# A layer-norm, gated-scan and ternary feed-forward block on one core: x turned by VectorE and memory in place of TensorE

## The chip, the cores and the metric

One core of one Trainium2 chip runs the kernel. The metric is the device time of one execution in microseconds; the median of 3 runs stands for a kernel.

## The reference, cut to what matters

```python
xn = _layernorm(x, axis=-1)          # x is 16 x 1024 x 256, f32
# attention part, P = 128 and PR = 64
pre = xn @ W_toP;  U = einsum(xn, W_U);  Fg = sigmoid(xn @ W_F)
t = (U * W_V).sum(-1) + pre
lam = sigmoid(Fg @ W_lam);  u_in = t @ B_mat
s[n] = lam[n] * s[n - 1] + u_in[n]    # a scan over time
h = (t + s @ C_mat) @ W_fromP
# feed-forward part, hidden size 1024; tern(w) is -1, 0 or 1 times a scale of its row
r = max(xn @ tern(w_fc).T + gate * (xn @ v.T @ fast_b.T @ u.T), 0)
out = x + h + (r * r) @ tern(w_proj).T
```

All products are over the 256 features, so TensorE needs xn with features on partitions, while the norm needs tokens on partitions: x has to be turned between the two.

## The kernel before, in words

The 16384 tokens are cut into 32 tiles of 512. The weights are prepared once, ahead of the first tile. Then every engine has a `tile_steps(i, k)` of its own, which `run_tiles` writes out for tiles 0 to 3, loops over for the 24 tiles 4 to 27, and writes out again for tiles 28 to 31. Each `tile_steps` runs over the eight blocks h of the hidden layer, and places work of other kinds, for this tile and the next ones, between the blocks by conditions such as `if h == 2`. That order by hand is the schedule; the engines follow their own lists in order and wait on semaphores.

To keep f32 precision every operand of a product is split in two parts: a rounded one (names with `_h`, written by ScalarE or a VectorE cast) and what is left (names with `_l`, a VectorE subtraction).

What one tile does, for tile i, with the names and lines used below:

- *norm*: VectorE takes statistics (`moments`, L546, four instructions); GpSimd makes mean and variance (`moments_of`, L346 to L368), VectorE a first guess of the reciprocal root (`guess`, L551), GpSimd refines it by three Newton turns of four instructions each (L361 to L364), each waiting for the one before; VectorE writes xn (`norm`, L558, four instructions).
- *turn*: TensorE turns xn by eight 128x128 transposes into two PSUM banks (`turn_x`, L768). ScalarE copies them rounded (`xT_high`, L419, two), VectorE subtracts (`xT_low`, L564, two).
- *gate, uz and t products*: six matmuls of 512 columns each (`split3`, L755), in `gate_product`, `uz_product` and `t_product`. `gates` (ScalarE, L424 and L426) makes fg and fg_h, `fg_low` (GpSimd, L375) makes fg_l, then `decay_product` (L787, L788), `decay_low` and `decay` (ScalarE), `z_low`, `decay_sum` and `scan` (VectorE, L570, L580, L589 to L595), and `c_product` (TensorE, L797 and L798), which waits for the last part of the scan.
- *hidden(h)*: five matmuls of 512 columns (L818, L819) into one of two banks. ScalarE makes Relu and Square of it (`relu` L446, `square` L452); VectorE casts (`split_q`, L601) and subtracts (L603).
- *project(h)*: eight matmuls of 256 columns (L826), which TensorE runs two blocks later (LAG = 2), so that the first two blocks of a tile carry blocks 6 and 7 of the tile before.
- *end of a tile*: `from_product` (twelve matmuls, L807) opens the two y banks and so waits until `y_scaled` (VectorE, L609) has read those of the tile before; `add_residual` (VectorE, L619) adds x; SyncE stores the tile and loads another (L302, L306).

TensorE's order in a tile i of the loop: at every h first hidden(h); then after h = 0 `turn_x(i+1)`, after h = 2 the gate product, after h = 3 uz, after h = 4 decay, after h = 6 t, after h = 7 c, all for tile i+1; after h = 2 also `from_product(i)`; then project of the block two before.

SyncE waits for the residual of tile i-1, stores it, and loads tile i+3 into one of four x buffers. Both are one transfer of 512 KB.

Of the kernel before, what the change touches and what calls it, by code (L numbers as in the profile page):

```python
# [40 lines left out]
LAG = 2  # L41
QR = 4
# [12 lines left out]
def ring_dma(tile, slot, ring):  # L55

    return at(tile, 16 // ring, 16 - slot * 16 // ring)


def build(nc, x, W_toP, W_U, W_F, W_V, W_lam, B_mat, C_mat, W_fromP, fast_b, w_fc, w_proj, u, v, gate, out):  # L60
# [11 lines left out]
    x_t = x.rearrange("b t d -> (b t) d").rearrange("(n c p) d -> n p c d", c=CH, p=P)  # L72
    out_t = out.rearrange("b t d -> (b t) d").rearrange("(n c p) d -> n p c d", c=CH, p=P)

    with ExitStack() as ctx:
# [64 lines left out]
        xbuf = sb("xbuf", [P, UNROLL, CH, D])  # L140
# [9 lines left out]
        xn = sb("xn", [P, CH, D])  # L150
# [30 lines left out]
        x_loaded = [sem(f"x_loaded{n}") for n in range(UNROLL)]  # L181
# [31 lines left out]
        xn_done = sem("xn_done")  # L213
        xT_ready = sem("xT_ready")
# [21 lines left out]
        qh_done = sem("qh_done")  # L236
# [38 lines left out]

        def is_tile(i, n):
            return isinstance(i, int) and i == n
# [3 lines left out]
        def _(sp):  # L281
# [3 lines left out]
            sp.dma_start(xbuf[:, 0, :, :], x_t[0]).then_inc(x_loaded[0], 16)  # L285
# [8 lines left out]
            for n in range(1, UNROLL):  # L294
                sp.dma_start(xbuf[:, n, :, :], x_t[n]).then_inc(x_loaded[n], 16)

            def tile_steps(i, k):
                if is_tile(i, 0):
                    return

                sp.wait_ge(added, at(i, 2, 0))
                sp.dma_start(out_t[bass.ds(i - 1, 1)].rearrange("n p c d -> p (n c) d"),  # L302
                             obuf[:, (k - 1) % 2, :, :]).then_inc(stored[(k - 1) % 2], 16)
                if isinstance(i, int) and i + 3 >= NT:
                    return
                sp.dma_start(xbuf[:, (k + 3) % UNROLL, :, :],  # L306
                             x_t[bass.ds(i + 3, 1)].rearrange("n p c d -> p (n c) d")
                             ).then_inc(x_loaded[(k + 3) % UNROLL], 16)
# [12 lines left out]
        def _(pool):  # L321
# [49 lines left out]
            def fg_low(i):  # L371

                pool.wait_ge(fgh_done, at(i, 1, 1))
                pool.wait_ge(decay_ready, at(i, 1, 0))
                pool.tensor_tensor(fg_l[:, :], fg[:, :], fg_h[:, :], ALU.subtract).then_inc(fgl_done, 1)  # L375

# [7 lines left out]
            fg_low(0)  # L384
# [12 lines left out]
        def _(act):  # L397
# [17 lines left out]
            def xT_high(i, k):  # L415
                for half in range(KD):
                    act.wait_ge(xT_ready, at(i, KD, half + 1))
                    act.wait_ge(p_ready, at(i, H, -H))
                    act.activation(xT_h[:, k % 2, half, :], m_bank[half][:, :], ACT.Copy).then_inc(xTh_done, 1)  # L419
# [23 lines left out]
            def relu(i, h):  # L443
                act.wait_ge(p_ready, at(i, H, h + 1))
                act.wait_ge(q_done, at(i, H, h - 1))
                act.activation(r_buf[:, h % 2, :], p_bank[h % 2][:, :], ACT.Relu,  # L446
                               scale=s1[:, h:h + 1]).then_inc(r_done, 1)
# [58 lines left out]
            def tile_steps(i, k):  # L506
                last = is_tile(i, NT - 1)
                for h in range(H):
                    if h == 0 and not is_tile(i, 0):
                        t_high(i)  # L510
                    relu(i, h)
                    if h == 5 and not last:
                        decay(i + 1)
                    square(i, h)
                    if is_tile(i, 0) and h == 0:
                        second_layer_out()
                        t_high(0)
                    if last:
                        continue
                    if h == 0:  # L520
                        xT_high(i + 1, k + 1)
                    if h == 2:
                        gates(i + 1)
                    if h == 3:
                        z_high(i + 1, k + 1)
                    if h == 4:
                        decay_low(i + 1)
# [5 lines left out]
        def _(dve):  # L533
# [8 lines left out]
            def moments(i, k):  # L542
                dve.wait_ge(x_loaded[k % UNROLL], ring_dma(i, k % UNROLL, UNROLL))
                dve.wait_ge(var_done, at(i, 1, 0))
                for c in range(CH):
                    dve.bn_stats(stats[:, c, :], xbuf[:, k % UNROLL, c, :]).then_inc(bn_done, 1)  # L546
# [7 lines left out]
            def norm(i, k, chunks):  # L554
                dve.wait_ge(rstd_done, at(i, 1, 1))
                dve.wait_ge(xT_ready, at(i, KD, 0))
                for c in chunks:
                    dve.tensor_scalar(xn[:, c, :], xbuf[:, k % UNROLL, c, :], mean[:, c:c + 1],  # L558
                                      rstd[:, c:c + 1], ALU.subtract, ALU.mult).then_inc(xn_done, 1)

            def xT_low(i, k):
                for half in range(KD):
                    dve.wait_ge(xTh_done, at(i, KD, half + 1))
                    dve.tensor_tensor(xT_l[:, k % 2, half, :], m_bank[half][:, :], xT_h[:, k % 2, half, :],  # L564
# [49 lines left out]
            def add_residual(i, k):  # L614
                dve.wait_ge(stored[k % 2], at(i, 8, 16 - 8 * (k % 2) - 16))
                for j in range(2):
                    dve.wait_ge(y_done, at(i, 2, j + 1))
                    cs = slice(2 * j, 2 * j + 2)
                    dve.tensor_tensor(obuf[:, k % 2, cs, :], y_sb[:, cs, :], xbuf[:, k % UNROLL, cs, :],  # L619
# [71 lines left out]
            ins.then_inc(low_ready, 1)  # L691
            z_low(0, 0)
# [272 lines left out]
```

## Time and profile before

| what | value |
|---|---|
| median of 3 runs | 835.35 us (834.19 to 837.18) |
| the profiled execution | 834.0 us, its span 832.2 us |
| TensorE matmul, weight load | 802.6 us (96% of the span), 693.0 us (83%) |
| VectorE, ScalarE, GpSimd | 661.9 us (80%), 490.6 us (59%), 244.4 us (29%) |
| granted TensorE clock | 0.9 in the first slices, then 0.9 or more of full speed; 1.00 in every stretch from 50 to 800 us |
| data moved | 37.41 MB, 45 GB/s over the span |

Busy time is how long an engine had an instruction in it. Matmuls overlap, so one matmul's own duration (0.40 us for 512 columns) is longer than its share of TensorE's time: what counts is the step from the start of one to the start of the next. The chain of work that ended last is followed back from the last instruction, at each step to what released it. Names such as `xT_h` are tiles of the kernel; `bank` is PSUM.

### The profile page before, as it was taken

Reading aid. Unit: us, or ns where it says so; the run is one execution under the profiler, and the core shown is the slowest. Engines: PE = TensorE matmul, PEld = TensorE weight load, DVE = VectorE, ACT = ScalarE, POOL = GpSimd, SP = SyncE. Lnnn points to the kernel's source line nnn. Section 1 sums busy time; section 2 is a strip of 40 time slices with the busy share of each in tenths; the row PEclk is TensorE's granted clock in tenths of the full one; section 3 lists DMA queues with packets and bytes.
Section 4 is the critical chain, followed back from the end, with each engine's and each line's share of the span. In section 5 each row is a group of like instructions: output and inputs, shape, how many; then the busy total and the mean of one; then the engine's idle time right before and its main releaser. Section 6 shows DMA issues by size and latency. Waiting matters only on the chain.

```text
span 832.2 us, 15341 instructions
## 1 busy us (share of the span) xinstructions
PE 802.6 (96%) x4752; PEld 693.0 (83%) x4752; DVE 661.9 (80%) x1232; ACT 490.6 (59%) x808; POOL 244.4 (29%) x753
## 2 busy tenths in 40 slices
PE   2699999999999999999999999999999999999997
PEld 2588888888888888888888888888888888888876
DVE  4868878877887877888887788787788888788774
ACT  3555666565665556566566566555656655655663
POOL 4431223332223333222333322333322233332200
PEclk9989999999999999999999999999999999999999
DMA  8000111101111110111110111111011111011001
GB/s 268 2 1 1 52 51 51 52 3 51 52 51 50 50 30 20 50 50 50 50 50 12 39 50 50 50 50 38 12 50 50 50 50 50 21 31 51 26 26 52
DMA packets 37949, 37.41 MB, mean 45 GB/s; under 512 B 2704, under 2 KB 37280, under 8 KB 37920
## 3 DMA queue, kind: packets, MB, share of 16 engines
q1 hardware_dynamic: 36000, 36.51, 14.1%
q10 hardware_dynamic: 1920, 0.54, 0.4%
q8 instruction: 15, 0.25, 0.1%
q14 instruction: 14, 0.11, 0.0%
HBM read 20.27 MB, written 16.78 MB: 45 GB/s over the span
## 4 chain that ended last, share of the span: by engine, by line
PE 94%; DVE 2%; issue 2%; POOL 1%; ACT 0%; DMA 0%; DVEq 0%
PE bank L826 29%; PE bank L818 28%; PE bank L755 16%; PE bank L819 7%; PE bank L807 6%; PE bank L768 4%; PE bank L797 1%; PE bank L788 1%; PE bank L787 1%; PE bank L798 1%; DVE sign L659 0%; DVE xn L558 0%; PE bank L876 0%; DVE s_row_inv L713 0%; DVE y_sb L609 0%
## 5 line engine op out<-in xcount | busy, mean ns | idle before, releaser
L446 ACT ACTIVATE r_buf<-bank,s 128x512 f32<-128x512 f32 x256 | 176.4, 689 | 293.0 <-PE bank L819 293.0
L826 PE MATMUL bank<-tern,q_h 128*128 128x256 f32 x1024 | 254.6, 283 | 0.8 <-DVE q_l L603 0.8
L826 PE MATMUL bank<-tern,q_l 128*128 128x256 f32 x1024 | 250.8, 279 | 0.0
L601 DVE CAST q_h<-q_buf 128x512 fp32r<-128x512 f32 x256 | 130.3, 509 | 138.2 <-ACT q_buf L452 136.9
L818 PE MATMUL bank<-xT_h,tern 128*128 128x512 f32 x512 | 202.4, 395 | 0.5 <-ACT low_st L495 0.5
L818 PE MATMUL bank<-xT_l,tern 128*128 128x512 f32 x512 | 202.8, 396 | 0.0
L826 PEld LDWEIGHTS bank<-tern,q_h 128*128 128x128 f32 x1024 | 192.6, 188 | 9.8 <-DVE q_l L603 1.0
L826 PEld LDWEIGHTS bank<-tern,q_l 128*128 128x128 f32 x1024 | 192.5, 188 | 8.5
L603 DVE TENSOR_TENSOR q_l<-q_buf,q_h 128x512 fp32r<-128x512 f32 x256 | 179.2, 700 | 8.8
L375 POOL TENSOR_TENSOR fg_l<-fg,fg_h 128x512 fp32r<-128x512 f32 x32 | 41.6, 1301 | 457.0 <-ACT fg_h L426 457.0
L452 ACT ACTIVATE q_buf<-r_buf 128x512 f32<-128x512 f32 x256 | 161.3, 630 | 10.9
L818 PEld LDWEIGHTS bank<-xT_h,tern 128*128 128x128 f32 x512 | 96.5, 188 | 12.7 <-ACT low_st L495 0.9
L818 PEld LDWEIGHTS bank<-xT_l,tern 128*128 128x128 f32 x512 | 96.3, 188 | 11.4
L819 PE MATMUL bank<-z_st,low_st 128*128 128x512 f32 x256 | 100.9, 394 | 0.0
L819 PEld LDWEIGHTS bank<-z_st,low_st 128*128 128x128 f32 x256 | 48.2, 188 | 11.3
L546 DVE BATCH_NORM_STATS2 stats<-xbuf 128x6 f32<-128x256 f32 x128 | 44.6, 411 | 7.9 <-DMA xbuf<-L_attn_x 7.9
L558 DVE TENSOR_SCALAR xn<-xbuf,mean,rstd 128x256 f32<-128x256 f32 x128 | 44.1, 407 | 1.1 <-POOL rstd L364 1.1
L609 DVE TENSOR_TENSOR y_sb<-bank,s_row 128x512 f32<-128x512 f32 x64 | 41.0, 682 | 1.3 <-PE bank L826 1.3
L564 DVE TENSOR_TENSOR xT_l<-bank,xT_h 128x512 fp32r<-128x512 f32 x64 | 41.1, 682 | 1.1 <-ACT xT_h L419 1.1
L619 DVE TENSOR_TENSOR obuf<-y_sb,xbuf 128x512 f32<-128x512 f32 x64 | 41.1, 679 | 0.0
L361 POOL TENSOR_TENSOR newton<-rstd 128x4 f32<-128x4 f32 x96 | 27.7, 289 | 42.1 <-DVE rstd L551 37.0
L807 PE MATMUL bank<-wfrom_h,t_h 128*128 128x256 f32 x128 | 38.9, 304 | 1.2 <-DVE y_sb L609 1.2
(136 smaller groups left out, 1170.9 us busy)
## 6 DMA issues: line engine op xcount, KB each, us to landing
xbuf<-L_attn_x SPq DMA_DIRECT2D x32, 512.0 KB, 4.5
out<-obuf SPq DMA_DIRECT2D x31, 512.0 KB, 3.2
wfc_nat<-L_ffn_w_fc SPq DMA_DIRECT2D x1, 1024.0 KB, 11.8
wpj_nat<-L_ffn_w_proj SPq DMA_DIRECT2D x1, 1024.0 KB, 9.2
wu_nat<-L_attn_W_U SPq DMA_DIRECT2D x1, 512.0 KB, 8.6
out<-obuf SPq DMA_DIRECT2D x2, 256.0 KB, 2.2
wv_all<-L_attn_W_V ACTq DMA_DIRECT2D x1, 256.0 KB, 5.4
wtop_nat<-L_attn_W_toP ACTq DMA_DIRECT2D x1, 128.0 KB, 6.6
```

The costliest lines, as they stand in the source:

```text
L375: pool.tensor_tensor(fg_l[:, :], fg[:, :], fg_h[:, :], ALU.subtract).then_inc(fgl_done, 1)
L446: act.activation(r_buf[:, h % 2, :], p_bank[h % 2][:, :], ACT.Relu, scale=s1[:, h:h + 1]).then_inc(r_done, 1)
L452: act.activation(q_buf[:, h % QR, :], r_buf[:, h % 2, :], ACT.Square).then_inc(q_done, 1)
L546: dve.bn_stats(stats[:, c, :], xbuf[:, k % UNROLL, c, :]).then_inc(bn_done, 1)
L558: dve.tensor_scalar(xn[:, c, :], xbuf[:, k % UNROLL, c, :], mean[:, c:c + 1], rstd[:, c:c + 1], ALU.subtract, ALU.mult).then_inc(xn_done, 1)
L601: dve.tensor_copy(q_h[:, h % QR, :], q_buf[:, h % QR, :]).then_inc(qh_done, 1)
L603: dve.tensor_tensor(q_l[:, h % QR, :], q_buf[:, h % QR, :], q_h[:, h % QR, :], ALU.subtract).then_inc(ql_done, 1)
L755: ins = pe.matmul(dst, w, m, start=start and n == 0, stop=stop and n == 3 * len(parts) - 1)
L807: pe.matmul(dst, t[:, toks], w[:, :], start=(c % 2 == 0 and n == 0), stop=False, skip_group_check=True)
L818: pe.matmul(dst, tern1[:, kd, cols], m[:, k % 2, kd, :], start=(kd == 0 and m is xT_h), stop=False)
L819: pe.matmul(dst, low_st[:, cols], z_st[:, k % 2, :], start=False, stop=True).then_inc(p_ready, 1)
L826: ins = pe.matmul(dst, m[:, h % QR, c * P:(c + 1) * P], tern2[:, h, :], start=False, stop=(h == H - 1 and m is q_l), skip_group_check=True)
```

## The change

From tile 2 on TensorE no longer turns x. The norm writes xn in another order of columns; VectorE transposes its 32x32 blocks by one instruction over 128x1024 (`turn_blocks`) into `xblk`; SyncE writes `xblk` to a scratch tensor in memory by four transfers of 128 KB (32 partitions each, in pieces of 512 bytes), waits for all four, and reads it back by a fifth of 512 KB (pieces of 2 KB) into `xT`, features on partitions (`place_x`). ScalarE's `xT_high` and VectorE's `xT_low` then read `xT` in place of PSUM. Tiles 0 and 1 are still turned by TensorE.

So that the blocks come out in time order, x is loaded in a second layout by four transfers of 128 KB (`load_x`, two buffers) for the norm, and in the old layout by one of 512 KB (`xres`, two buffers) for the residual. Every transfer is on SyncE's queue. Per tile SyncE now issues: the store, the load of xres, four writes, the read back, four loads of x.

Other work is placed anew. GpSimd loses `fg_low` to VectorE. Of the eight casts of `split_q` ScalarE takes five (blocks 1, 3, 4, 5, 7) as a second Square from `r_buf`. On TensorE the uz product follows the gate product after h = 2, decay goes to h = 5, and t and c both go to the end of the tile, after project(5). On VectorE the order in a tile is now, each followed by `split_q(h)`: h = 0 moments(i+2), xT_low(i+1); h = 1 t_low(i), y_scaled(i-1), guess(i+2); h = 2 add_residual(i-1); h = 3 fg_low(i+1), norm(i+2); h = 4 turn_blocks(i+2); h = 5 z_low(i+1), decay_sum(i+1); h = 6 scan(i+1). On ScalarE xT_high(i+1) goes ahead of relu(1), decay_low(i+1) ahead of relu(5), decay(i+1) ahead of relu(6), z_high(i+1) behind square(4).

The diff, cut to its core:

```diff
+ACT_CASTS = (1, 3, 4, 5, 7)
+PUTS = 4 * 16
...
+    x_n = x.rearrange("b t d -> (b t) d").rearrange("(n a c s) d -> n a s c d", a=4, c=CH, s=32)
+    turned = nc.dram_tensor("turned", [2 * KD * 4, 32, 4, P], F32, kind="Internal").ap()
+    turned_out = turned.rearrange("(n k) r a f -> n a r k f", n=2)
+    turned_in = turned.rearrange("(n k b) r a f -> n (b r) k (a f)", n=2, k=KD)
...
-        xbuf = sb("xbuf", [P, UNROLL, CH, D])
+        xbuf = sb("xbuf", [P, 2, CH, D])
+        xres = sb("xres", [P, 2, CH, D])
+        xblk = sb("xblk", [P, KD * 4, P])
+        xT = sb("xT", [P, KD, TOK])
...
+            def load_x(i, slot):
+                for a in range(4):
+                    src = x_n[i, a] if isinstance(i, int) else x_n[bass.ds(i, 1), a].rearrange("n s c d -> s (n c) d")
+                    sp.dma_start(xbuf[32 * a:32 * a + 32, slot, :, :], src).then_inc(x_loaded[slot], 16)
...
-            sp.dma_start(xbuf[:, 0, :, :], x_t[0]).then_inc(x_loaded[0], 16)
+            load_x(0, 0)
...
+            def place_x(i, k):
+                sp.wait_ge(xTl_done, at(i, KD, 0))
+                sp.wait_ge(blk_done, at(i, 1, -1))
+                for a in range(4):
+                    sp.dma_start(turned_out[k % 2, a], xblk[32 * a:32 * a + 32, :, :]).then_inc(blk_put, 16)
+                sp.wait_ge(blk_put, at(i, PUTS, -PUTS))
+                sp.dma_start(xT[:, :, :], turned_in[k % 2]).then_inc(xT_moved, 16)
...
+                if not is_tile(i, 0):
+                    sp.wait_ge(added, at(i, 2, 0))
...
+                place_x(i + 2, k + 2)
...
+                load_x(i + 4, k % 2)
...
-                if not is_tile(i, NT - 1):
-                    fg_low(i + 1)
                 if not (isinstance(i, int) and i + 2 >= NT):
                     moments_of(i + 2)
...
+                    act.wait_ge(xT_moved, at(i, 16, -16))
                     act.wait_ge(p_ready, at(i, H, -H))
-                    act.activation(xT_h[:, k % 2, half, :], m_bank[half][:, :], ACT.Copy).then_inc(xTh_done, 1)
+                    act.activation(xT_h[:, k % 2, half, :], xT[:, half, :], ACT.Copy).then_inc(xTh_done, 1)
...
+                if h in ACT_CASTS:
+                    act.wait_ge(q_used, at(i, H, h + 1 - QR))
+                    act.activation(q_h[:, h % QR, :], r_buf[:, h % 2, :], ACT.Square).then_inc(qh_act_done, 1)
...
+            def turn_blocks(i):
+                dve.wait_ge(xn_done, at(i, CH, CH))
+                if not is_tile(i, 2):
+                    dve.wait_ge(blk_put, at(i, PUTS, -2 * PUTS))
+                dve.transpose(xblk[:, :, :].rearrange("p g f -> p (g f)"), xn[:, :]).then_inc(blk_done, 1)
...
-                dve.tensor_copy(q_h[:, h % QR, :], q_buf[:, h % QR, :]).then_inc(qh_done, 1)
-                dve.wait_ge(qh_done, at(i, H, h + 1))
+                if h in ACT_CASTS:
+                    dve.wait_ge(qh_act_done, casts(i, h, ACT_CASTS))
+                else:
+                    dve.tensor_copy(q_h[:, h % QR, :], q_buf[:, h % QR, :]).then_inc(qh_dve_done, 1)
...
             ins.then_inc(low_ready, 1)
+            fg_low(0)
             z_low(0, 0)
...
-                    if not last:
-                        if h == 0:
-                            turn_x(i + 1)
-                        if h == 2:
-                            gate_product(i + 1, k + 1)
-                        if h == 3:
-                            uz_product(i + 1, k + 1)
-                        if h == 4:
-                            decay_product(i + 1)
-                        if h == 6:
-                            t_product(i + 1, k + 1)
-                        if h == 7:
-                            c_product(i + 1)
+                    if first and h == 0:
+                        turn_x(1)
+                    if h == 2 and not last:
+                        gate_product(i + 1, k + 1)
+                    if h == 2 and not last:
+                        uz_product(i + 1, k + 1)
+                    if h == 5 and not last:
+                        decay_product(i + 1)
...
                         project(i - 1, h - LAG + H)
+                    if h == 7 and not last:
+                        t_product(i + 1, k + 1)
+                    if h == 7 and not last:
+                        c_product(i + 1)
```

## Rows read from the trace of the kernel before

**Rows 1.** The chain that ended last, from the page: share of the span by engine.

```profile
PE 94%; DVE 2%; issue 2%; POOL 1%; ACT 0%; DMA 0%; DVEq 0%
```

**Rows 2.** Busy time by stretch, one tile of the loop: us, then each engine, clock, DMA.

```profile
386.40:410.97 24.57, 24.57 (x148) 21.22 (x146) 20.06 (x38) 14.89 (x25) 7.50 (x23) 1.00 0.14 42
```

**Rows 3.** Timeline of that tile, TensorE and one ScalarE row: start, duration, instruction.

```profile
386.40 0.28 PE L826 MATMUL bank<-tern,q_h 128*128 128x256 f32 x1
...
387.34 0.39 PE L818 MATMUL bank<-xT_h,tern 128*128 128x512 f32 x1
...
388.51 1.04 PE L768 MATMUL bank<-ident,xn 128*128 128x128 f32 x8
...
388.79 0.69 ACT L446 ACTIVATE r_buf<-bank,s 128x512 f32<-128x512 f32 x1 [0.93 <-PE bank L819]
...
389.50 0.28 PE L826 MATMUL bank<-tern,q_l 128*128 128x256 f32 x1
...
394.75 0.40 PE L755 MATMUL bank<-xT_h,wf_l 128*128 128x512 f32 x1
...
395.27 0.28 PE L807 MATMUL bank<-wfrom_l,t_h 128*128 128x256 f32 x1
...
410.09 0.39 PE L819 MATMUL bank<-z_st,low_st 128*128 128x512 f32 x1
...
410.97 0.28 PE L826 MATMUL bank<-tern,q_h 128*128 128x256 f32 x1
```

**Rows 4.** Groups of instructions by line and form, whole span: count | busy us, mean ns.

```profile
L603 DVE TENSOR_TENSOR q_l<-q_buf,q_h 128x512 fp32r<-128x512 f32 x256 | 179.2, 700 | 8.8
...
L452 ACT ACTIVATE q_buf<-r_buf 128x512 f32<-128x512 f32 x256 | 161.3, 630 | 10.9
L601 DVE CAST q_h<-q_buf 128x512 fp32r<-128x512 f32 x256 | 130.3, 509 | 138.2 <-ACT q_buf L452 136.9
...
L589 DVE TENSOR_TENSOR_SCAN s_seq<-lam,s_seq,bank 64x512 f32<-64x512 f32 x16 | 20.3, 1266 | 0.0
...
L659 DVE SCALAR_TENSOR_TENSOR sign<-wpj_nat,s_half,sign 128x1024 f32<-128x1024 f32 x2 | 2.5, 1278 | 0.0
...
L652 DVE TENSOR_SCALAR sign<-wpj_nat,s_neg 128x1024 f32<-128x1024 f32 x2 | 1.4, 748 | 0.0
```

**Rows 5.** Timeline of VectorE at the end of the same tile.

```profile
410.84 0.69 DVE L603 TENSOR_TENSOR q_l<-q_buf,q_h 128x512 fp32r<-128x512 f32 x1
411.45 1.38 DVE L558 TENSOR_SCALAR xn<-xbuf,mean,rstd 128x256 f32<-128x256 f32 x4
412.74 0.42 DVE L601 CAST q_h<-q_buf 128x512 fp32r<-128x512 f32 x1
```

**Rows 6.** Timeline of GpSimd in the same tile: Newton steps with VectorE idle, then busy.

```profile
401.83 0.20 POOL L362 TENSOR_TENSOR newton<-newton,var_half 128x4 f32<-128x4 f32 x1
402.11 0.20 POOL L363 TENSOR_TENSOR newton<-newton,c_three_half 128x4 f32<-128x4 f32 x1
...
404.30 0.65 POOL L362 TENSOR_TENSOR newton<-newton,var_half 128x4 f32<-128x4 f32 x1
405.03 0.65 POOL L363 TENSOR_TENSOR newton<-newton,c_three_half 128x4 f32<-128x4 f32 x1
```

**Rows 7.** Timeline of SyncE's queue in the same tile.

```profile
406.99 0.39 SPq L302 DMA_DIRECT2D out<-obuf  x1
407.58 0.38 SPq L306 DMA_DIRECT2D xbuf<-L_attn_x  x1
```

**Rows 8.** DMA issues: count, KB each, median us from issue to landing.

```profile
xbuf<-L_attn_x SPq DMA_DIRECT2D x32, 512.0 KB, 4.5
out<-obuf SPq DMA_DIRECT2D x31, 512.0 KB, 3.2
...
out<-obuf SPq DMA_DIRECT2D x2, 256.0 KB, 2.2
```

**Rows 9.** The chain that ended last, in order of time, ahead of the first tile.

```profile
44.28 1.39 DVE xn L558 x4
```

More of the change, by code:

```diff
@@ L41 @@
 LAG = 2
+ACT_CASTS = (1, 3, 4, 5, 7)
+DVE_CASTS = tuple(n for n in range(8) if n not in ACT_CASTS)
+PUTS = 4 * 16
 QR = 4
@@ L52, in at, with ring_dma @@
     return max(value, 0) if isinstance(value, int) else value
-def ring_dma(tile, slot, ring):
-    return at(tile, 16 // ring, 16 - slot * 16 // ring)
+def ring_dma(tile, slot, ring, one):
+    return at(tile, one // ring, one - slot * one // ring)
 def build(nc, x, W_toP, W_U, W_F, W_V, W_lam, B_mat, C_mat, W_fromP, fast_b, w_fc, w_proj, u, v, gate, out):
@@ L274, in run_tiles, with turned_by_pe, in_time, first_xT @@
                 tile_steps(NT - UNROLL + k, k)
+        def turned_by_pe(i):
+            return isinstance(i, int) and i < 2
+        def in_time(row):
+            return row.rearrange("p (a c s) -> p c a s", a=4, c=CH)
+        def first_xT(half):
+            return m_bank[half][:, :].rearrange("p (c a s) -> p c a s", a=4, c=CH)
+        def casts(i, h, of):
+            return at(i, len(of), sum(n <= h for n in of))
         def is_tile(i, n):
@@ L719, in tile_steps @@
                         t_low(0)
-                        continue
-                    if h == 0:
+                    if h == 0 and two_more:
+                        moments(i + 2, k + 2)
+                    if h == 0 and not last:
+                        xT_low(i + 1, k + 1)
+                    if h == 1 and not first:
                         t_low(i)
-                    if h == 1 and not last:
-                        xT_low(i + 1, k + 1)
-                    if h == 2 and not is_tile(i, 0):
+                    if h == 1 and not first:
                         y_scaled(i - 1)
-                    if h == 2 and two_more:
-                        moments(i + 2, k + 2)
+                    if h == 1 and two_more:
+                        guess(i + 2)
+                    if h == 2 and not first:
+                        add_residual(i - 1, k - 1)
+                    if h == 3 and not last:
+                        fg_low(i + 1)
+                    if h == 3 and two_more:
+                        norm(i + 2, k + 2, range(CH))
                     if h == 4 and two_more:
-                        guess(i + 2)
-                    if h == 4 and not last:
+                        turn_blocks(i + 2)
+                    if h == 5 and not last:
                         z_low(i + 1, k + 1)
@@ L734, in tile_steps @@
                         decay_sum(i + 1)
-                    if h == 5 and not is_tile(i, 0):
-                        add_residual(i - 1, k - 1)
                     if h == 6 and not last:
                         scan(i + 1, k + 1)
-                    if h == 7 and two_more:
-                        norm(i + 2, k + 2, range(CH))
-                    split_q(i, h)
+                    if not (first and h == 0):
+                        split_q(i, h)
             run_tiles(dve, tile_steps)
```

122 lines of the change are left out of this document (75 added, 47 removed).

## The prediction

> **What bounds the kernel now.** I read the chain of waits first: TensorE holds 94% of it [rows 1]. Then the busy time of one tile of the loop: TensorE 24.57 of 24.57 us, VectorE 20.06, ScalarE 14.89 [rows 2]. So a tile costs what TensorE issues in order, and I take its timeline apart [rows 3]. Project's first matmul is at 386.40 and again at 410.97: 24.57 us a tile. Eight matmuls of project take 387.34 - 386.40 = 0.94 (0.117 each), five of hidden 388.51 - 387.34 = 1.17 (0.233 each). Three places are dearer than their matmuls:
> - the turn: it starts at 388.51 and project's second matmul is at 389.50. Without it that would be 0.12 later than 388.51, so it costs **0.87**;
> - from_product: from the last gate matmul (394.75) to the second of from_product (395.27) are 0.52, where 0.233 + 0.117 = 0.35 would do: **0.17**, the wait for y_scaled;
> - c_product: from the last hidden matmul (410.09) to the next project (410.97) are 0.88 for three steps of 0.233 = 0.70: **0.18**, the wait for the scan's last part.
> What is left, 24.57 - 0.87 - 0.35 = 23.35 us, are matmuls that the change keeps.
>
> **Removed.** The turn goes from tiles 2 to 31: 30 x 0.87 = 26.1 us, all of it on the path.
>
> **TensorE's two waits.** In the new order y_scaled stands a block earlier and from_product six matmuls later; c_product comes after project(5) and six t matmuls. I cost the waits at nothing if the schedule below holds: 24 loop tiles x 0.35 = 8.4 us gained. Bounds: 0 (they come back) and 30 x 0.35 = 10.5.
>
> **The new schedule of a tile**, by durations of before, t = 0 at the first matmul of hidden(0). TensorE without waits: hidden(0) ends at 1.17, the gate product starts at 5.39, from_product at 8.19, project(0) at 9.6, project(3) at 16.4, project(4) at 18.5, project(5) at 20.6, c_product at 22.9, the tile ends at 23.35.
> - Relu starts 0.28 after the next work's first matmul and takes 0.69 [rows 3]; Square takes 0.63 [rows 4]. So relu(0) runs 1.45 to 2.14 and square(0) to 2.8; xT_high at two more of 0.63 is done at 3.4 and 4.05; xT_low at two steps of 0.61 [rows 5] runs from 3.4 to 4.75. The gate product has 0.6 to spare.
> - VectorE goes on in order. A two-input step is 0.61, the four norm instructions 1.29 [rows 5], a cast 0.51 [rows 4]. Split_q(0) 1.12, t_low 0.61, y_scaled 1.22 (done at 7.7, from_product opens its second bank 0.7 after 8.19), guess 0.17: 7.9. Then q_l(1), two residuals, split_q(2) and fg_low, 3.56 in all: 11.4. The twelve Newton steps on GpSimd go 0.28 apart with VectorE idle and 0.73 apart beside its work [rows 6]: five done by 11.4, seven more take 2.0, so norm starts at 13.4. It ends at 14.7, q_l(3) at 15.3 (project(3) has 1.1 to spare).
> - The transpose is in no row. By rows of 128x1024 it is between 0.75 (the one-input row) and 2.56 (twice the two-input row of 1.28) [rows 4]; I take **1.28**, one pass at the slower rate: 16.6.
> - The tail: q_l(4), z_low, decay_sum to 18.4; ScalarE has cast(5) done at 19.1 and lam at 19.7; q_l(5) to 19.8 (0.8 to spare), scan 1.27 [rows 4], its cast and subtraction to 22.2; c_product has 0.7 to spare.
> For the transpose only a page has a price: the Trainium skill, VectorE: DVE Perf Modes, section The three transpose paths, gives 311 ns for 128x128 of two bytes on VectorE, an estimate of 8 x 0.31 = 2.5 us here; by it everything after 15.3 moves by 1.2, and the sum stays as it is unless the memory trip below is at its longest, too.
>
> Sums per tile: VectorE 20.06 - 5 casts x 0.51 + 1.28 + fg_low 0.61 = 19.4 of 23.35. That xn is written in pieces of 32 I cost at nothing (as many elements; at most as much again, 1.3, which VectorE's total would still hold). ScalarE 14.89 + 5 x 0.63 = 18.0. Neither is the bound; their order is what could be.
>
> **The memory trip**, from the transpose's end to xT. SyncE's issues are 0.59 apart [rows 7], so the fourth write goes out at 0.15 + 3 x 0.59 = 1.9. Landing: a store of 512 KB takes 3.2, one of 256 KB 2.2, hence 1.2 + 1.0 per 256 KB; the load's 4.5 agrees, since it stands 0.59 behind a store of its size (1.2 + 4.0 - 0.6 = 4.6) [rows 8]. The writes take to 1.9 + 1.7 = 3.6 at best, and to 0.15 + 1.2 + 4 x 1.0 = 5.4 if pieces of 512 bytes cost what those of 1 KB do. The read back is 0.2 + 3.2. Trip **7.0 to 8.8, taken 7.9**: xT lands at 16.6 + 7.9 = 24.5, and xT_high of the next tile wants it at 23.35 + 2.8 = 26.15. Hidden, with 1.6 to spare. Of the other transfers, store and xres go out behind add_residual at t = 10 and 4.6 later are done, ahead of the writes; the four loads of x are issued behind the read back and have a tile and a half. If the cover goes, what waits is ScalarE's queue at xT_high (relu(1) behind it), VectorE at xT_low, and TensorE at the gate product.
>
> **Ahead of the first tile.** Three more issues stand before the weights: 0 (the queue is full anyway) to 3 x 0.59 = 1.8; taken 0.8. fg_low(0) now stands in VectorE's list, whose work up to xn of tile 1 is on the chain there [rows 9]: 0.6. Together +1.4 (0 to 2.4). The tail after the last tile has the same steps: the casts of ScalarE stand where VectorE's stood.
>
> **Sum** against the profiled execution: 834.0 - 26.1 - 8.4 + 1.4 = 800.9. It lay 1.35 under the median (835.35), so the median to expect is **802**. Under 0.3% (2.5 us) a measurement of this kernel can't tell from no change.
>
> **Rivals.**
> 1. *The trip sets the pace: slower.* There is a ring: xT_low (3.4), VectorE's list to the transpose's end (16.6), the trip D, the first xT_high with its hand-over (0.75), the next xT_low. It takes 13.2 + D + 0.75 and sets the tile where that is above 23.35, so from D = 9.4; the tile of before is reached at D = 10.6. If each of the two legs took the 4.5 us of the loads, D = 1.9 + 4.5 + 0.2 + 4.5 = 11.1, the tile 25.05, and 30 x 1.7 = 51 more: about **853**. For it: write and read are in series, and no row shows memory read right after it was written; against: stores land in 2.2 and 3.2 us, and the 4.5 has a store ahead of it [rows 8]. The Trainium skill, VectorE: DVE Perf Modes, section Rules for kernel authors, has 128x128 transposes on TensorE where PSUM will do as their target; by that rule the change would lose, and what the trace says against it is that TensorE alone is full here. Chance 0.10.
> 2. *Partly given back.* The transpose at 2.56 and the trip at 8.8 make the ring 13.2 + 1.28 + 8.8 + 0.75 = 24.03: 30 x 0.68 = 20 more, **822**. Or the 0.6 to 0.8 spare at the gate, q_l(5) or c_product are not there, and the two waits return in another place: +8.4, **811**. For it: all these margins are under 1.2 us, and any release late by more shows whole. Against: the sums leave VectorE 4 us a tile. Chance 0.31 (806 to 830).
> 3. *No gain*, the ring at about the old tile by chance: 833 to 838, chance 0.04. That the turn was hidden anyway is excluded: it stands in TensorE's own stream, with nothing idle around it [rows 3].
>
> **How the numbers follow.** The forecast has 0.52 (799 to 806), rival 2 0.31, rival 3 0.04, rival 1 0.10, and 0.03 goes to under 799 (both waits gone everywhere, nothing lost at the start: 797). Faster by over 0.3%: 0.52 + 0.31 + 0.03 = 0.86; same 0.04; slower 0.10. The range 797 to 826 holds the forecast and most of rival 2.
>
> **What would show it.** A loop tile of 23.3 to 23.5 us between project's first matmuls; no L768 row after tile 1; no wait on the gate, from and c products; a VectorE transpose of 0.75 to 2.6 us; from the first write's issue to xT's landing 7 to 9 us, and ScalarE not waiting for a transfer at xT_high. Wrong, if ScalarE's xT_high waits for xT by over 0.6 us in each tile (rival 1 or 2), or if project waits for q_l.

## The result

The changed kernel takes 811.99 us (median of 4 runs, 809.55 to 812.5) against 834.77 for the kernel before (832.15 to 837.18): ratio 0.972, 95% interval 0.969 to 0.976, faster by 2.8%. The profiled execution took 811.62 us, its span is 809.8. The forecast was 802, the range 797 to 826.

**The profile after.** The page's busy times and its chain by engine:

```profile
PE 771.3 (95%) x4512; PEld 675.3 (83%) x4512; DVE 618.1 (76%) x1134; ACT 568.9 (70%) x968; POOL 222.8 (28%) x721
PE 86%; issue 6%; DVE 5%; POOL 1%; ACT 1%; DVEq 0%; ACTq 0%; SPq 0%
```

TensorE held 94% of the chain before [rows 1]; now it is 86%, and 11% are "issue" and VectorE. That is the first sign of a second limit. One tile, from project's first matmul at 403.21 to the next at 426.55, is the counterpart of [rows 2]:

```profile
379.87:403.21 23.34, 23.34 (x139) 20.55 (x138) 18.69 (x36) 17.25 (x29) 6.82 (x22) 1.00 0.43 114
403.21:426.55 23.34, 23.34 (x140) 20.55 (x139) 18.08 (x33) 17.24 (x29) 6.75 (x22) 1.00 0.42 111
```

The second row is that tile, the first is the one ahead of it. TensorE is busy 23.34 of 23.34 us, without a gap (24.57 before); ScalarE has 17.24. VectorE has 18.69 in the tile ahead; the 18.08 behind it lacks a part of the statistics, which come late there, as the next rows show. Of the 31 distances between neighbouring from_products, 24 are 23.33 or 23.34. VectorE's timeline ahead of that tile's end, then SyncE's queue for the same stretch:

```profile
414.93 1.38 DVE L618 TENSOR_SCALAR xn<-xbuf,mean,rstd 128x256 f32<-128x256 f32 x4 [1.76 <-POOL rstd L417]
...
416.83 1.24 DVE L625 STREAM_TRANSPOSE xblk<-xn 128x1024 f32<-128x1024 f32 x1
...
424.58 1.29 DVE L681 TENSOR_TENSOR q_l<-q_buf,q_h 128x512 fp32r<-128x512 f32 x2
430.35 1.41 DVE L598 BATCH_NORM_STATS2 stats<-xbuf 128x6 f32<-128x256 f32 x4 [4.47 <-issue]
```

```profile
418.16 1.85 SPq L339 DMA_DIRECT2D turned<-xblk  x4
422.07 0.38 SPq L341 DMA_DIRECT2D xT<-turned  x1
422.65 1.83 SPq L320 DMA_DIRECT2D xbuf<-L_attn_x  x4
```

The transpose takes 1.24 us, and the read back is issued 3.9 us after the first write. The DMA table has the landing:

```profile
turned<-xblk SPq DMA_DIRECT2D x120, 128.0 KB, 2.5
xT<-turned SPq DMA_DIRECT2D x30, 512.0 KB, 4.4
```

So xT lands at 422.07 + 4.4 = 426.5, a trip of 8.4 us from the transpose's end at 418.07. ScalarE starts the next xT_high at 428.2: 1.7 us to spare.

The last row of VectorE's timeline is what the prediction's sum does not have: 4.47 us in which VectorE waits for nothing that the trace shows. The waits that belong to it:

```profile
DVE stats L598 <- issue: 22.7, 5, 4.7
PE bank L839 <- DVE xT_l L639: 10.9, 5, 2.3
ACT xT_h L467 <- DMA xT<-turned: 0.2, 1, 0.2
```

Five times (22.7 us in all, 4.7 the longest) VectorE stands still ahead of the first instruction of a loop turn: the loop runs over four tiles in six turns, so it turns back five times, and each of the five shows it. xT_low then comes late and TensorE waits for it at the gate product, 10.9 us over the same five. The third row says that the memory trip is not the cause: ScalarE waited for it once, 0.2 us. The chain in order of time has the same wait at 232, 330, 425, 521 and 617 us, and the tile that each belongs to is long (27.25 us the first, 25.7 to 25.9 the others). Three of the five rows:

```profile
329.65 4.79 issue
...
425.35 4.79 issue
...
521.06 4.99 issue
```

What moved in that stretch (DMA view of 425.3 to 430.4 us) is the tail of the loads of x and two packets of another kind, on the queue that the page calls "instruction":

```profile
q1 hardware_dynamic: 471, 0.42, 36.1%
q14 instruction: 2, 0.02, 1.9%
```

The two are of 8192 bytes each. Over the whole span that queue has 42 packets, against 14 before.

**Where the time went.** From from_product of tile 0 to that of tile 30 the stretch is 35.2 us shorter once the five long tiles are put at 23.33; the five cost 3.92 + 2.37 + 2.38 + 2.57 + 2.38 = 13.6; the start is 0.4 longer, the tail 1.2 shorter. (In the start and the tail the uz product, 1.4 us, is left out, since it went from behind these from_products to ahead of them.) -35.2 + 13.6 + 0.4 - 1.2 = -22.4; the spans differ by 832.2 - 809.8 = 22.4.

The first of the five is dearer because TensorE's clock fell after its pause. Windows of 238 to 244 us, and one behind the fourth turn, the granted clock in the third column from the end:

```profile
238.00:240.00 2.00, 0.00 (x0) 0.00 (x0) 2.00 (x6) 1.27 (x3) 1.11 (x2) 1.00 0.01 4
240.00:242.00 2.00, 1.95 (x7) 1.58 (x8) 1.97 (x4) 0.00 (x0) 1.77 (x8) 0.80 0.00 0
242.00:244.00 2.00, 2.00 (x7) 1.52 (x6) 2.00 (x5) 1.08 (x2) 1.24 (x4) 0.50 0.00 0
...
528.95:533.00 4.05, 4.05 (x23) 3.51 (x24) 4.01 (x9) 1.09 (x2) 3.05 (x10) 1.00 0.00 0
```

TensorE had stood idle for 2.22 us up to 240.05; then the granted clock fell to 0.50 (1.2 GHz; the 0.80 is the mean of the window in which it fell), and the twelve matmuls of the gate and uz products took 4.55 us instead of 2.80. After a pause of 2.31 us, up to 528.92 at the fourth turn, the clock stayed at 1.00, so the pause alone does not decide it.

### The profile page after: what moved, and what is told of

Its sections match the earlier page's. It is cut to its first block, busy times and chain, and to the rows that moved or that the text cites. A ratio compares the mean times of both kernels' runs of the same rounds, so it can differ in the third digit from the quotient of the medians.

```text
span 809.8 us, 15704 instructions
## 1 busy us (share of the span) xinstructions
PE 771.3 (95%) x4512; PEld 675.3 (83%) x4512; DVE 618.1 (76%) x1134; ACT 568.9 (70%) x968; POOL 222.8 (28%) x721
## 4 chain that ended last, share of the span: by engine, by line
PE 86%; issue 6%; DVE 5%; POOL 1%; ACT 1%; DVEq 0%; ACTq 0%; SPq 0%
PE bank L912 27%; PE bank L904 26%; PE bank L839 16%; PE bank L905 7%; PE bank L893 6%; PE bank L874 1%; DVE s_seq L664 1%; PE bank L873 1%; DVE stats L598 1%; PE bank L883 1%; PE bank L884 1%; DVE xT_l L639 1%; DVE q_l L681 1%; ACT r_buf L497 1%; PE bank L962 0%
## 5 line engine op out<-in xcount | busy, mean ns | idle before, releaser
L497 ACT ACTIVATE r_buf<-bank,s 128x512 f32<-128x512 f32 x256 | 174.6, 682 | 150.3 <-PE bank L905 145.2
L912 PE MATMUL bank<-tern,q_h 128*128 128x256 f32 x1024 | 251.9, 281 | 0.9 <-DVE q_l L681 0.9
L681 DVE TENSOR_TENSOR q_l<-q_buf,q_h 128x512 fp32r<-128x512 f32 x256 | 173.1, 687 | 47.2 <-ACT q_h L506 43.5
L402 POOL TENSOR_TENSOR mean<-stats 128x4 f32<-128x4 f32 x32 | 8.9, 278 | 411.5 <-DVE stats L598 405.0
L904 PEld LDWEIGHTS bank<-xT_l,tern 128*128 128x128 f32 x512 | 96.0, 187 | 12.6
L506 ACT ACTIVATE q_h<-r_buf 128x512 fp32r<-128x512 f32 x160 | 98.6, 616 | 0.0
L639 DVE TENSOR_TENSOR xT_l<-xT,xT_h 128x512 fp32r<-128x512 f32 x60 | 38.7, 687 | 39.5 <-ACT xT_h L467 39.5
L598 DVE BATCH_NORM_STATS2 stats<-xbuf 128x6 f32<-128x256 f32 x128 | 44.8, 414 | 30.7 <-issue 22.7
L414 POOL TENSOR_TENSOR newton<-rstd 128x4 f32<-128x4 f32 x96 | 45.3, 472 | 79.4 <-DVE rstd L603 74.2
L679 DVE CAST q_h<-q_buf 128x512 fp32r<-128x512 f32 x96 | 40.4, 421 | 4.3 <-ACT q_buf L503 3.3
L415 POOL TENSOR_TENSOR newton<-newton,var_half 128x4 f32<-128x4 f32 x96 | 39.7, 414 | 7.5
```

The costliest lines, as they stand in the source:

```text
L414: link(tt(newton[:, :], rstd[:, :], rstd[:, :], ALU.mult))
L506: act.activation(q_h[:, h % QR, :], r_buf[:, h % 2, :], ACT.Square).then_inc(qh_act_done, 1)
L598: dve.bn_stats(stats[:, c, :], xbuf[:, k % 2, c, :]).then_inc(bn_done, 1)
L639: dve.tensor_tensor(xT_l[:, k % 2, half, :], xT[:, half, :], xT_h[:, k % 2, half, :], ALU.subtract).then_inc(xTl_done, 1)
L681: dve.tensor_tensor(q_l[:, h % QR, :], q_buf[:, h % QR, :], q_h[:, h % QR, :], ALU.subtract).then_inc(ql_done, 1)
L904: pe.matmul(dst, tern1[:, kd, cols], m[:, k % 2, kd, :], start=(kd == 0 and m is xT_h), stop=False)
```

## The experiments

Two questions: is the wait at the turn really one of fetching instructions, and of what does it depend; and did the terms of the sum come out right for their own reasons.

**1. All tiles written out.** No loop on any engine.

```diff
-            for i in range(UNROLL):
-                tile_steps(i, i)
-            with eng.Fori(1, NT // UNROLL - 1) as turn:
...
+            for i in range(NT):
+                tile_steps(i, i % UNROLL)
```

> Theory F (at each turn of the loop VectorE waits 4.8 us for its own instructions, and TensorE loses 2.4 to 3.9 us of it, 13.7 us in five turns): with all 32 tiles written out there is no turn, every tile takes 23.33 us, and the time falls from 812 to about 798. Rival C (VectorE waits there for x, whose loads are in flight then): the tiles' order is the same, so five waits of 4.5 us or more stay and the time is about 812. Rival B (each jump back has a price of its own, whatever the program): as theory F, 798.

Measured: 798.12 us (796.27 to 799.43), ratio to before 0.955 (0.953 to 0.957). No "issue" row on VectorE at any tile. Removing the turn removes the wait and 13.9 us, the 13.6 of the accounting. The instruction queue still moves 35 packets (42 in the changed kernel), so packets on it cost nothing by themselves.

**2. A loop over two tiles.** Twelve turns in place of six, with half the body.

```diff
-            with eng.Fori(1, NT // UNROLL - 1) as turn:
-                for k in range(UNROLL):
-                    tile_steps(turn * UNROLL + k, k)
+            with eng.Fori(2, NT // 2 - 2) as turn:
+                for k in range(2):
+                    tile_steps(turn * 2 + k, k)
```

> The loop runs over two tiles in place of four (12 turns, VectorE's body half as long). Theory F, where the length of the body decides: no wait of VectorE at a turn, 798 us. Rival B, where each jump back has its price: 11 jumps in place of 5, so six more at 2.4 us, about 826. Rival C: about 812.

Measured: 796.88 us (795.9 to 798.91), ratio to before 0.955 (0.953 to 0.957). The page's chain and its instruction queue:

```profile
PE 94%; DVE 2%; issue 2%; POOL 1%; ACT 0%; SPq 0%; DVEq 0%; ACTq 0%
q14 instruction: 13, 0.11, 0.0%
```

TensorE has its 94% again and the packets are back to 13. Twice as many turns cost nothing, so it isn't the branch by itself that costs: with half the body behind it there is no wait. This version, three lines away from the changed kernel, is with experiments 1, 9 and 11 (796.9 to 798.6, closer together than the noise) the fastest of the study.

**3. The loads of x moved away from the turn.** Load of x(i+3) behind xres, not of x(i+4) behind the read back.

```diff
+                    if not (isinstance(i, int) and i + 3 >= NT):
+                        load_x(i + 3, (k + 1) % 2)
...
                 place_x(i + 2, k + 2)
-                if isinstance(i, int) and i + 4 >= NT:
-                    return
-                load_x(i + 4, k % 2)
```

> The four loads of x for the norm are issued behind xres of the next tile in place of behind the read back, so that they are not in flight when VectorE jumps back. If the wait is instructions that share the transfer engines with these loads (theory F with contention): the wait falls from 4.8 to 2 or 3 us, of which the slack ahead of xT_low hides 2.4, so 798 to 803. Rival C: no wait, 798. If the wait has nothing to do with transfers (rival B): 4.8 us stay, 812.

Measured: 804.67 us (802.51 to 805.21), ratio to before 0.963 (0.961 to 0.965), between the two. The waits:

```profile
DVE stats L597 <- issue: 16.0, 5, 3.2
PE bank L838 <- DVE xT_l L638: 4.2, 5, 0.9
```

All five are there, 3.2 each instead of 4.5, and TensorE loses 0.8 at each instead of 2.2. The DMA view of the third of them, 423.36 to 426.53 us:

```profile
DMA packets 2, 0.02 MB, mean 5 GB/s; under 512 B 0, under 2 KB 0, under 8 KB 0
q14 instruction: 2, 0.02, 2.4%
```

The DMA engines moved two packets, both of the instruction queue. VectorE's list is that of the changed kernel, so transfers in flight make the wait longer, and some 3 us of it is there without any.

**4. The kernel before, written out.** The same edit as in 1, on the kernel before.

> The kernel before with all tiles written out. Its trace shows no wait of VectorE at a turn of the loop. Theory F: the same within 3 us (about 834). Rival B: the price was there but hidden, so the same too. If writing out saves time by other means (register arithmetic ahead of waits, 24 tiles), it shows here: TensorE's from and c waits would fall and the time with them, at most by 8 us.

Measured: 833.32 us (831.99 to 834.25), ratio to before 0.998 (0.996 to 0.999). The kernel before had next to nothing to gain there, since it has no such wait; the wait came with the change.

**5. The kernel before with a longer body.** Seven tiny writes a tile on VectorE; they take 0.06 us each.

```diff
...
+                for n in range(7):
+                    dve.memset(pad[:, 4 * n:4 * n + 4], 0.0)
                 for h in range(H):
```

> The kernel before with seven tiny VectorE writes to an unused tile in front of every tile, so that VectorE's loop body is 250 instructions long in place of 222 (after the change it is 247). If the length of the body decides whether a turn costs VectorE its instructions: an idle stretch of some 3.5 us with no releaser at each of the five turns, and some 27 more fetches on the instruction queue (14 before, 42 after the change); the time by at most 2 us a turn more, 835 to 845. If it was the new transfers that made the wait: no such stretch, 834 to 838.

Measured: 860.38 us (one run; before 835.03): 25 us more, far above the 835 to 845 expected. The waits appear, two at each of the five turns. VectorE at one of them:

```profile
346.98 0.15 DVE L708 MEMSET pad<- 128x4 f32 x4 [2.41 <-issue]
349.27 0.12 DVE L708 MEMSET pad<- 128x4 f32 x3 [2.14 <-issue]
```

One wait ahead of the body's first instruction and a second four instructions later; the page counts 39 instruction packets in place of 14. TensorE then waits up to 3.5 us for xT_low, and its clock falls. Windows of that place:

```profile
350.00:352.00 2.00, 0.00 (x0) 0.00 (x0) 1.97 (x5) 0.38 (x1) 0.00 (x0) 0.79 0.01 4
352.00:354.00 2.00, 1.58 (x4) 1.30 (x5) 1.97 (x5) 0.00 (x0) 0.00 (x0) 0.50 0.00 0
354.00:358.00 4.00, 4.00 (x18) 3.71 (x17) 2.95 (x8) 1.08 (x2) 1.38 (x1) 0.50 0.00 0
```

So a kernel in which nothing is turned on VectorE gets the same wait from 28 more instructions in its loop. What made it dearer than expected is the second wait and the clock, which stood at 0.50 for some 7 us at two of the five turns, for half as long at two and not at all at the first. The first turn costs 3.8 us against the tiles of before, the other four 4.9 to 6.1, so the clock is some 7 of the 25 us.

**6. The changed loop moved by 16 instructions.** Sixteen tiny writes once ahead of the loop, on VectorE.

```diff
...
             ins.then_inc(low_ready, 1)
+            for n in range(16):
+                dve.memset(pad[:, 4 * n:4 * n + 4], 0.0)
             fg_low(0)
```

> The changed kernel with sixteen tiny VectorE writes ahead of the first tile: the loop's body keeps its 247 instructions and stands 16 instructions later in the program. If its length decides: the same five waits, about 813. If its place against some boundary of the program decides: the waits go, about 799.

Measured: 803.76 us (one run). Five waits again, but of 3.2 us:

```profile
DVE stats L599 <- issue: 15.8, 5, 3.2
```

The place in the program changes the length of the wait, with the same work in every tile and the same transfers. In each of the five waits one packet of the instruction queue is moved here, where the changed kernel has two.

**7. Each write to memory issued twice**, the first time to a part that nobody reads. It lengthens the trip, and puts more transfers in flight.

```diff
...
-                for a in range(4):
-                    sp.dma_start(turned_out[k % 2, a], xblk[32 * a:32 * a + 32, :, :]).then_inc(blk_put, 16)
+                for n, a in [(n, a) for n in (2, 0) for a in range(4)]:
+                    sp.dma_start(turned_out[k % 2 + n, a], xblk[32 * a:32 * a + 32, :, :]).then_inc(blk_put, 16)
...
```

> Each of the four writes of the turned blocks is issued twice, the first time to a region that nobody reads, which lengthens the memory trip and nothing else. By the trace after the change the ring is 12.6 (xT_low to the transpose's end) + 8.4 (trip) + 0.65 (first xT_high) = 21.7 against 23.33, so 1.7 to spare. Eight issues and their queue add 2 to 3 us: the ring becomes 23.7 to 24.7, ScalarE waits for xT at xT_high in each tile, a tile takes that time, and the whole 812 + 30 x (0.4 to 1.4) = 823 to 853. If the trip had no bearing (far more to spare): 812 to 814.

Measured: 844.34 us (one run), slower than before. One tile of SyncE's queue, and the waits:

```profile
311.75 4.28 SPq L340 DMA_DIRECT2D turned<-xblk  x8
317.97 0.38 SPq L342 DMA_DIRECT2D xT<-turned  x1
```

```profile
ACT xT_h L468 <- DMA xT<-turned: 41.3, 30, 3.1
DVE stats L599 <- issue: 28.0, 5, 6.0
```

The read back goes out 6.2 us after the first write instead of 3.9 and lands 4.7 later: a trip of 11.0. ScalarE now waits for it in every tile. The prediction's ring with this trace's own list (xT_low at 405.48 to the transpose's end at 418.07 is 12.6) is 12.6 + 11.0 + 0.75 = 24.35 against a tile of 23.33, 30 x 1.0 = 31 us; the tiles without a turn take 24.28 on average. VectorE's waits at the turns are 5.3 longer in all. From from_product of tile 0 to that of tile 31 it is 766.2 instead of 734.2: 32 more. The ring exists and costs about what it was said to; the changed kernel is 1.6 us a tile on the good side of it.

**8. The uz product put back** behind hidden(3), so that from_product follows the gate product as it did before.

```diff
-                    if h == 2 and not last:
+                    if h == 3 and not last:
                         uz_product(i + 1, k + 1)
```

> One part of the new order undone: the uz product goes back behind hidden(3), so from_product starts 1.4 earlier, at 6.8 of the tile, while y_scaled's two halves are done at 7.0 and 7.6. Theory (the order took the from wait away): it waits 0.2 to 0.4 a tile again, 818 to 824. Rival (the wait is gone by the shorter tile alone): 812.

Measured: 820.84 us (one run). Loop tiles without a turn are 23.72 us, 0.39 more than 23.33 (0.37 over all tiles without one). The waits:

```profile
DVE stats L598 <- issue: 19.8, 5, 4.1
PEld bank L893 <- DVE y_sb L687: 15.7, 24, 1.0
```

The second is the wait for y_scaled, in 24 tiles. So the new place of uz is worth 30 x 0.37 = 11 us by the tiles; 9.2 of it shows in the profiled execution (820.84 against 811.62), because the five turns cost 11.8 here in place of 13.6. The first from_product comes 1.3 earlier and the stretch from that of tile 30 on is 1.5 longer: there uz only changes sides. VectorE's wait at the turn is 3.7 to 4.1 us, at the same place in the program and with fewer transfers in flight (166 packets in the third wait, 317 in the changed kernel's).

**9. The loop at another place.** Six tiles written out ahead of it and six behind, five turns of four tiles; the body is the same, no work is added.

```diff
-            for i in range(UNROLL):
-                tile_steps(i, i)
-            with eng.Fori(1, NT // UNROLL - 1) as turn:
+            for i in range(6):
+                tile_steps(i, i % UNROLL)
+            with eng.Fori(0, 5) as turn:
                 for k in range(UNROLL):
-                    tile_steps(turn * UNROLL + k, k)
-            for k in range(UNROLL):
-                tile_steps(NT - UNROLL + k, k)
+                    tile_steps(turn * UNROLL + 6 + k, (6 + k) % UNROLL)
+            for i in range(26, NT):
+                tile_steps(i, i % UNROLL)
```

> The changed kernel with six tiles written out ahead of its loop instead of four and six behind it instead of four: the loop still runs over four tiles, its body is still 247 VectorE instructions, but it stands at 275 to 522 of VectorE's program instead of 207 to 454, and turns back four times instead of five. No work is added. Theory length (a body of 247 is too long, wherever it stands): the four turns wait 3.5 to 4.8 us on VectorE as before, TensorE loses some 2.7 at each, so 812.0 - 2.7 = 809 (807 to 811). Theory place (what counts is where the body's ends lie, in blocks of 256 instructions by the rival's guess): no wait at the turns, or a much shorter one, and 796 to 800, as with all tiles written out (798.1) and with the loop over pairs (796.9).

Measured: 798.61 us (797.63 to 799.9), ratio to before 0.957 (0.956 to 0.959); no wait at its four turns. The page:

```profile
PE 95%; DVE 2%; issue 2%; POOL 1%; ACT 0%; SPq 0%; DVEq 0%; ACTq 0%
q14 instruction: 20, 0.16, 0.1%
```

The theory that a body of 247 instructions is too long wherever it stands falls: the same body, further on in the program, has no wait.

**10. The kernel before moved by 24 instructions.** 24 tiny writes once, ahead of its loop.

```diff
...
+            for n in range(24):
+                dve.memset(pad[:, 4 * n:4 * n + 4], 0.0)
             run_tiles(dve, tile_steps)
```

> The kernel before with 24 writes of four columns to an unused buffer on VectorE, once, ahead of its loop: the body keeps its 222 instructions and stands at 242 to 464 instead of 218 to 440. They take 24 x 0.06 = 1.5 us once. Theory length: no wait at the turns, 834 to 838. Theory place (a body that ends at 454 or later is the one that waits, as the changed kernel's at 207 to 454 and 223 to 470 and the lengthened one's at 246 to 496): five turns with a VectorE wait of 2 to 5 us each, TensorE loses about 5 at each as in the lengthened kernel, 850 to 862.

Measured: 835.23 us (one run, before 834.33), no wait at the turns, 14 instruction packets. Place alone falls too, in the form given: a body that ends at 464 has no wait, where the changed kernel's ends at 454 and has one. (The fuller count behind experiment 12 has them the other way round.)

**11. The casts back on VectorE**, on the version with the loop over two tiles.

```diff
-ACT_CASTS = (1, 3, 4, 5, 7)
+ACT_CASTS = ()
```

> The version with the loop over two tiles (796.9), and the five casts a tile that the change gave to ScalarE put back on VectorE; body 121 instructions. VectorE then has about 19.4 + 5 x 0.51 = 21.9 of 23.35 us a tile, ScalarE 14.9. Theory sums (an engine that is not full costs nothing): 797 to 800, tile 23.33. Theory order (what counts is when a step of VectorE's list comes, and the spare there is under 1.2): the scan's end is late by up to 1.5 at c_product, q_l(5) at project(5) by some tenths; tile 23.8 to 24.8, so 812 to 842, with waits of TensorE for VectorE's residuals or state in every tile.

Measured: 797.76 us (one run), against 796.88 with ScalarE's casts: the same. Tiles are 23.31 to 23.34 us, as the one below is, but for two of 23.40 and 23.72:

```profile
403.00:426.33 23.33, 23.33 (x140) 20.52 (x139) 20.73 (x40) 14.79 (x25) 7.47 (x22) 1.00 0.41 112
```

VectorE has 20.73 of 23.33 in place of 18.69, and TensorE does not wait for it in this tile. So the casts' move to ScalarE is worth nothing here; the sums were right, and the walk through VectorE's list, which I expected to come late by up to 1.5 us, was too tight (the casts take 0.42 here, not 0.51, and the trace has the scan's rows done in time).

**12. The changed loop moved by 8 instructions**, as in 6.

> The changed kernel with 8 writes of four columns to an unused buffer on VectorE, once, ahead of its loop: the body of 247 instructions stands at 215 to 462, between 207 to 454 and 223 to 470, which both wait. Theory blocks: what counts is how many boundaries of equal blocks of the program the body crosses, and the seven places tried so far fit blocks of 64 with a boundary at 209 or 210 (four crossed in all three that wait, three or fewer in the others); from 215 to 462 only three lie (273, 337, 401), so no wait at the five turns, and 797 to 800. Theory neighbours: a place between two that wait waits too, 3.2 to 4.8 us on VectorE at each turn, and 803 to 813.

Measured: 808.35 us (804.78 to 809.18), ratio to before 0.967 (0.965 to 0.970). Five waits:

```profile
DVE stats L599 <- issue: 19.3, 5, 4.0
```

Blocks of 64 fall. What the twelve runs leave is this. In each kernel that has the wait the loop's five turns all have it, and in the others none. The places as first counted (VectorE's instructions, register operations included, those that only wait left out) do not sort them. The packed trace has every instruction that VectorE executed, those that only wait included, and as many at one turn as at the next. Counted so, the places sort. In the table "a to b" says that a instructions stand ahead of the loop's body and that the b-th is its branch.

| kernel | loop body, first count | loop body, by the trace | wait at a turn, us |
|---|---|---|---|
| before | 218 to 440 | 286 to 546 | none |
| before, moved by 24 | 242 to 464 | 310 to 570 | none |
| before, longer body | 246 to 496 | 314 to 603 | 2.4 and 2.1 |
| changed | 207 to 454 | 282 to 576 | 4.5 |
| changed, moved by 8 | 215 to 462 | 289 to 583 | 3.9 |
| changed, moved by 16 | 223 to 470 | 297 to 591 | 3.2 |
| changed, loop from tile 6 | 275 to 522 | 381 to 675 | none |
| changed, loop over two tiles | 207 to 334 | 281 to 431 | none |

Experiments 3, 7 and 8 stand where the changed kernel does, 282 to 576, and all have the wait (3.2, 5.6 and 4.0 on average); experiment 11 stands at 302 to 446 and has none. Suppose that the program is cut into blocks of 256 instructions, with one boundary behind the first 315 to 319 and the next 256 further on, behind 571 to 575. Then every body that waits reaches into three blocks, and every other lies in two. The lengthened kernel's second wait fits as well: 319 instructions stand ahead of it. By this reading the changed kernel reaches over the second boundary by five instructions at most, and the kernel before, moved by 24, stops just short of it. The reading was made after the last run, so no run has tested it, and with margins as small as these a count that is off by a few would upset it.

The Trainium skill, Runtime: NRT & Kernel Launch, section Instruction fetch mechanics, states such blocks: the instruction memory of most engines holds two blocks of 256 instructions, filled ahead in order, and a taken branch whose target is in neither has to wait until it is fetched. The runs agree in kind (packets of the instruction queue in the wait, none of the wait when the body is short or the loop gone) and, with the trace's count, in size; the price, 2.1 to 4.7 us a wait, is the runs', the section has none.

## Why the prediction was right, and where it was not

The sign and the range held, and the mechanism of the gain is the one forecast; the number is 10 us off by a term that wasn't in the sum.

- **The tile.** Predicted 23.35 without waits, measured 23.33 to 23.34. The turn and the two waits together were put at 34.5 us; the 30 tiles gave 35.2. Experiment 8 shows that uz's place is worth 0.39 a tile at from_product in the new order, where I had 0.17 for the wait in the old one; c_product's part was not tried by itself.
- **The schedule.** xT_low at 3.4 after hidden(0)'s first matmul (402.05), as predicted; the norm at 12.9 (13.4); the transpose's end at 16.0 (16.6); its duration 1.24 (1.28). So the row chosen as the nearest, the two-input one, was the right price. The Trainium skill, VectorE: DVE Perf Modes, section The three transpose paths, led to an estimate of 2.5 us; the trace has half of that for 128x1024 of four bytes.
- **The trip.** 8.4 us against 7.9, 1.7 to spare against 1.6. Writes of 512-byte pieces landed in 2.5 us each, overlapped; the read back took 4.4 where I had 3.2, more like the loads of x. A part of that is the four loads issued behind it, which the prediction took to have no effect on it: in experiment 3, which has them elsewhere, its median is 3.6. Two errors of about 1 us with opposite signs. Rival 1 (the trip sets the pace) did not happen, but experiment 7 put it there with 2.6 us more of trip, and its price was right.
- **The rule against the change.** The Trainium skill, VectorE: DVE Perf Modes, section Rules for kernel authors, puts 128x128 transposes on TensorE. Without the wait at the loop's turn the change as a whole is 4.5% faster than the kernel that follows that rule (experiments 1 and 2): where TensorE alone is full, what leaves it is a gain.
- **Ahead of the first tile.** Predicted +1.4 for SyncE's issues and fg_low; the start is 0.4 longer, though the first from_product comes 1.8 later, of which 1.4 is the uz product now ahead of it. That step was wrong in its make-up, and small. The tail, costed at nothing, gave 1.2.
- **The step that failed: the sum per tile, and with it the sum.** "VectorE 20.06 - 5 casts x 0.51 + 1.28 + fg_low 0.61 = 19.4" counts what VectorE executes (18.7 measured). It counts no instruction that the trace doesn't record as busy: the register operations and further waits that new steps bring, and the program that they make longer. Five turns at 2.4 to 3.9 us were 13.6 us, and without them the profiled execution would have been 798, below the forecast of 800.9. Rival 2 names 811 among its results; that the measured time is next to it is chance, since its cause (a margin at the gate, q_l(5) or c_product that isn't there) was not what happened: outside the turns no margin failed.

Could it have been seen beforehand? The page of before has 14 packets on the instruction queue and no "issue" wait on VectorE at its turns. The diff could be counted: VectorE's body goes from 222 to 247 instructions without those that only wait, from 260 to 294 with them. What no row of before shows is that there is a size or a place from which a turn costs something.

## What to carry to other kernels

When a tuned loop gets more instructions, count its body on each engine, register operations and instructions that only wait included, and look in the trace for "issue" waits at the loop's first instruction and for packets of the instruction queue that grow with the turns. Where they show, a shorter body (fewer tiles a turn) is the first thing to try: three lines gave 15 us here, two thirds of what the change itself had brought (22.8). A step off a full engine pays whole as long as the longer way round, worked out as a ring, stays under the tile.

## What the runs showed of the hardware

- A wait at a loop's turn costs VectorE 2.1 to 4.7 us (6.0 with the doubled writes in flight), during which packets of 8 KB of the instruction queue arrive: two in the changed kernel, one in each wait of experiments 5 and 6. The same body 99 instructions further on (by the trace's count), or half of it, costs nothing. Why the wait shrinks from 4.5 to 3.9 to 3.2 as the loop is moved by 8 and 16 is open.
- Transfers in flight lengthen that wait: at the same place in the program it is 3.2 us at the longest with nothing moving besides the two packets (experiment 3), 4.1 with some of the loads of x (experiment 8), 4.7 with more of them (the changed kernel), 6.0 with twice the writes besides (experiment 7).
- TensorE's clock went to 0.50 after some pauses of 2.2 to 3.5 us and stayed at 1.00 after others as long (2.31 us at 529 us in the changed kernel, 3.43 at 251 us in experiment 5). At the first turn of the changed kernel that added 1.5 us to the pause; in experiment 5 it is some 7 of 25.
